# Self attention: the next batch's norm is transposed and modulated in place in steps 7 to 10 and split in steps 15 to 18, and the values are projected first

**Trace summary.** How to read it: one execution, slowest core, us unless ns; L and a number is a source line. 1 busy time by engine, 2 the same in 40 slices (tenths; PEclk the granted TensorE clock), 3 DMA queues, 4 the chain that set the end, 5 groups by cost and what they waited for, 6 DMA issues and landing times. The chain is left out here.

```text
span 2708.2 us, 45389 instructions
## 1 busy us (share of the span) xinstructions
PE 2485.3 (92%) x13712; PEld 1858.5 (69%) x13712; DVE 1555.7 (57%) x4076; ACT 1262.4 (47%) x2712; POOL 999.8 (37%) x1234
## 2 busy tenths in 40 slices
PE   7789999768999999999998699999699999999997
PEld 4367676456776767767675467776478888888886
DVE  3168787556666566666665377777455424442442
ACT  1155555248687777868777345454241111111110
POOL 0024444336666566665665224444301101110111
PEclk9889999979999999999999889999899999999999
DMA  9511221243232332323232212212232001100100
GB/s 274 147 64 57 79 76 57 76 132 93 77 86 73 95 98 62 106 67 93 71 93 79 67 56 69 97 66 85 73 115 78 20 31 50 51 19 32 50 35 16
DMA packets 129476, 207.43 MB, mean 77 GB/s; under 512 B 39902, under 2 KB 40671, under 8 KB 129263
## 3 DMA queue, kind: packets, MB, share of 16 engines
q1 hardware_dynamic: 119023, 171.36, 22.0%
q0 software_dynamic: 10240, 33.56, 3.3%
HBM read 115.87 MB, written 38.65 MB: 57 GB/s over the span
## 5 line engine op out<-in xcount | busy, mean ns | idle before, releaser
L1374 DVE CUSTOM_DVE_ANT_0 s_scores<-s_ps_score,s_mask_add 128x512 f32<-128x512 f32 x512 | 334.3, 687 | 276.6 <-PE s_ps_score L1443 273.0
L1258 POOL TENSOR_SCALAR s_probs<-s_probs,s_inv 128x512 f32<-128x512 f32 x512 | 348.4, 693 | 310.6 <-DVE s_inv L1381 309.2
L1301 ACT ACTIVATE s_probs<-s_scores,s_low_score 128x512 f32<-128x512 f32 x512 | 366.1, 717 | 83.0 <-DVE s_low_score L1374 64.2
L1623 ACT ACTIVATE m_hid<-m_ps_hid,m_b 128x512 f32<-128x512 f32 x128 | 88.3, 690 | 572.8 <-PE m_ps_hid L104 535.5
L1310 ACT COPY s_probs_t<-s_ps_turn 128x512 f32<-128x512 f32 x512 | 271.5, 581 | 138.6 <-PE s_ps_turn L1453 138.6
L798 POOL TENSOR_TENSOR x_probs<-x_probs,x_inv 128x308 f32<-128x308 f32 x256 | 194.7, 764 | 328.1 <-DVE x_inv L906 326.5
L1453 PEld LDWEIGHTS s_ps_turn<-ident,s_probs 128*128 128x128 f32 x2048 | 236.1, 143 | 109.2 <-issue 58.0
L1453 PE MATMUL s_ps_turn<-ident,s_probs 128*128 128x128 f32 x2048 | 275.7, 279 | 37.3 <-ACT s_probs_t L1310 37.3
L850 ACT ACTIVATE x_probs<-x_scores 128x308 f32<-128x308 f32 x256 | 118.0, 461 | 333.3 <-DVE x_scores L916 332.2
L1651 DVE CAST m_hh<-m_hid 128x512 fp32r<-128x512 f32 x128 | 54.3, 424 | 371.9 <-ACT m_hid L1623 371.9
L1595 POOL TENSOR_TENSOR m_res<-m_res,m_gated 128x512 f32<-128x512 f32 x32 | 41.4, 1295 | 486.0 <-DVE m_gated L1664 485.4
(11 more groups left out here) (165 smaller groups left out, 5356.1 us busy)
## 6 DMA issues: line engine op xcount, KB each, us to landing
s_stack<-s_high_part SPq DMA_DIRECT2D x512, 64.0 KB, 2.0
x_after_cross<-x_res POOLq DMA_DIRECT2D x64, 256.0 KB, 2.3
norm_x<-x_after_cross SPq DMA_DIRECT2D x16, 1024.0 KB, 8.0
s_stack<-s_with_cos SPq DMA_DIRECT2D x256, 64.0 KB, 2.0
p_w<-L_xcond_adaLN_W SPq DMA_DIRECT2D x9, 1024.0 KB, 14.5
norm_x<-x SPq DMA_DIRECT2D x8, 1024.0 KB, 5.4
x_res<-x SPq DMA_DIRECT2D x8, 1024.0 KB, 5.1
s_res<-x_after_cross SPq DMA_DIRECT2D x8, 1024.0 KB, 6.8
```

Of the source, the lines that this page charges most:

```text
L1258: pool.tensor_scalar(tile, tile, inv[:, n % PR:n % PR + 1], 0.0, ALU.mult, ALU.add).then_inc(probs_done.sem, 1)
L1301: act.activation(probs[:, n % PR, :], scores[:, n % 2, :], ACT.Exp, bias=low_score[:, n % PR:n % PR + 1], scale=-1.0, accum_out=sums[:, n ...
L1374: dve.tensor_tensor_reduce(scores[:, n % 2, :], score_ps[n % 2][:, :], mask_add[:, 2 * half + n % 2, :], 1.0, BIG, ALU.add, ALU.min, low_s ...
```

**Old kernel.**

| what | value |
|---|---|
| median of 3 runs | 2709.57 us (2706.79 to 2710.13) |
| the profiled execution, its own time | 2709.89 us |
| its span | 2708.2 us, mean granted clock 0.96 |
| busy over the span | PE 92%, DVE 57%, ACT 47%, POOL 37% |
| self attention | about 543 to 1524 us of the span |
| PE waits in 640 to 1420 us | on `s_probs_t` (ACT) for transposes 26.4 us in 14 waits; for `attend` 4.3 us in 10; before scores, "issue", 4.1 us in 2; on `s_xl` 0.4 us |
| ACT, one instruction | exp 717 ns, copy of transposed probabilities 581 ns, modulation 791 ns, rounding 0.62 us |
| DVE, one instruction | mask 687 ns, remainder 692 ns, rope multiply 691 ns, shuffle 740 ns |
| granted clock in 872 to 880 us | 0.83, then 0.50; PE busy 1.67 and 4.00 us of 4 |
| stack DMAs of one group | 24 issues between 900.24 and about 915.5 us, landing 2.0 us after issue |
| last batch, no work for a next one, 1420 to 1500 us | PE busy 65.17 us of 80, granted clock 1.00 |

**Task.**

```python
x_norm = _ln(x, norm1_w) * (1 + sc_msa) + sh_msa          # per batch
t = (x_norm[:, :n] @ qkv_W).reshape(b, n, 3, H, HD)       # and the same for the other half
q, k, v = _apply_rope(t[:, :, 0]), _apply_rope(t[:, :, 1]), t[:, :, 2]
self_out = softmax(mask(q @ k.T / sqrt(HD))) @ v @ attn_out_W
x = x + g_msa * self_out
```

**Change tried.** The four transposes of the next batch's norm move from steps 14 to 17 to steps 7 to 10, statistics to 0 and 2, and normalisation to 3 and 5. ScalarE writes the modulated result back over `x` in place of the buffer `full`; the rounding to `xh` and the remainder `xl` become operations of their own, in steps 15 to 17 (ScalarE, behind `head`) and 16 to 18 (VectorE, ahead of `head`). The dense products of the next batch start with the two values, in 17, 18, 20 and 21; the first query and key follow in 22 to 25 (before: 19 to 22). The splits behind them move from 24 and 25 to 26 and 27, and those of the batch's last group from 16 and 17 to 18 and 19. Query and key 2 and 3 stay in 27 to 30. `gated` gets a buffer of its own, and the weights are loaded values first.

```diff
-DENSE_NEXT = {19: [("qk", 0, 0)], 20: [("qk", 0, 1)], 21: [("qk", 1, 0)], 22: [("qk", 1, 1)],
-              23: [("value", 0, 0)], 24: [("value", 0, 1)], 25: [("value", 1, 0)], 26: [("value", 1, 1)],
+DENSE_NEXT = {17: [("value", 0, 0)], 18: [("value", 0, 1)], 20: [("value", 1, 0)], 21: [("value", 1, 1)],
+              22: [("qk", 0, 0)], 23: [("qk", 0, 1)], 24: [("qk", 1, 0)], 25: [("qk", 1, 1)],
               27: [("qk", 2, 0)], 28: [("qk", 2, 1)], 29: [("qk", 3, 0)], 30: [("qk", 3, 1)]}
-STATS_AT, APPLY_AT = (4, 6), (11, 12)
-TURN_AT = (14, 15, 16, 17)
-SPLIT_NOW = {0: 2, 1: 3, 8: 4, 9: 5, 16: 6, 17: 7}
-SPLIT_NEXT = {24: 0, 25: 1}
+STATS_AT, APPLY_AT = (0, 2), (3, 5)
+TURN_AT = (7, 8, 9, 10)
+HIGH_AT, LOW_AT = (15, 15, 16, 17), (16, 16, 17, 18)
+SPLIT_NOW = {0: 2, 1: 3, 8: 4, 9: 5, 18: 6, 19: 7}
+SPLIT_NEXT = {26: 0, 27: 1}
...
-        gate, gated = sb("gate", [P, D]), full
+        gate, gated = sb("gate", [P, D]), sb("gated", [P, 2, D])
...
-                   -SCALE if j == 0 else 1.0) for j in range(3) for c in range(KC)]
+                   -SCALE if j == 0 else 1.0) for j in (2, 0, 1) for c in range(KC)]
...
+        def full(ch):
+            return bf["x"][:, :, ch * P:(ch + 1) * P]
...
+                        for ch in range(KC):
+                            if LOW_AT[ch] == n:
+                                norm_low(b + 1, ch)
...
                     head(b, n)
+                    if after:
+                        for ch in range(KC):
+                            if HIGH_AT[ch] == n:
+                                norm_high(b + 1, ch)
...
-                act.activation(full[:, ch % 2, :], dense[ch % 2][:, :], ACT.Identity, bias=bf["mod"][:, 1, ch, :],
-                               scale=bf["mod"][:, 0, ch, :]).then_inc(act_dense.sem, 1)
-                act.wait_ge(act_dense.sem, act_dense.at(b, ch + 1))
-                act.copy(xh[:, ch, :], full[:, ch % 2, :]).then_inc(nm.high.sem, 1)
+                act.activation(full(ch), by_tile(dense[ch % 2][:, :]), ACT.Identity, bias=bf["mod"][:, 1, ch, :],
+                               scale=bf["mod"][:, 0, ch, :]).then_inc(norm_full.sem, 1)
+
+            def norm_high(b, ch):
+                if ch == 0:
+                    act.wait_ge(dense_mm.sem, dense_mm.at(b, 0))
+                act.wait_ge(norm_full.sem, norm_full.at(b, ch + 1))
+                act.copy(by_tile(xh[:, ch, :]), full(ch)).then_inc(nm.high.sem, 1)
...
+            def norm_low(b, ch):
+                dve.wait_ge(nm.high.sem, nm.high.at(b, ch + 1))
+                dve.tensor_tensor(by_tile(xl[:, ch, :]), full(ch), by_tile(xh[:, ch, :].bitcast(F32)), ALU.subtract).then_inc(nm.low.sem, 1)
...
             def dense_part(b, kind, i, half):
-                u = DENSE.index((kind, i))
+                if (kind, i) == ("value", 0):
+                    pe.wait_ge(nm.low.sem, nm.low.at(b, 2 * half + 2))
                 if half == 0:
-                    if u == KC:
-                        pe.wait_ge(nm.low.sem, nm.low.at(b, KC))
```

More of the change, by code:

```diff
@@ L1020 @@
 ROT = [(d + HD // 2) % HD for d in range(HD)]
-DENSE = [("norm", n) for n in range(KC)] + [("qk", 0), ("qk", 1), ("value", 0), ("value", 1), ("qk", 2), ("qk", 3),
-                                            ("value", 2), ("value", 3)] + [("qk", n) for n in range(4, 8)]
+DENSE = [("value", 0), ("value", 1), ("qk", 0), ("qk", 1), ("qk", 2), ("qk", 3), ("value", 2), ("value", 3)] + [("qk", n) for n in range(4, 8)]
 DENSE_NOW = {0: [("value", 2, 0)], 1: [("value", 2, 1)], 2: [("value", 3, 0), ("value", 3, 1)],
@@ L1061, in self_phase @@
         stored = count("stored", TT, 16, base=0)
-        dense_mm = count("dense_mm", 16)
-        act_dense = count("act_dense", 8)
+        dense_mm, value_out = count("dense_mm", 12), count("value_out", KC)
+        norm_mm, norm_full = count("norm_mm", KC), count("norm_full", KC)
         cos_done, shuffled = count("cos_done", 8), count("shuffled", 8)
@@ L1077, in self_phase @@
         wo = sb("wo", [P, KC, D])
-        full = sb("full", [P, 2, S])
         xh, xl = sb("xh", [P, KC, S], F32R), sb("xl", [P, KC, S], F32R)
@@ L1096, in self_phase, with by_tile, schedule @@
         chunks = [(w_qkv[c * P:(c + 1) * P, j * D:(j + 1) * D], wh[:, c, j * D:(j + 1) * D], wl[:, c, j * D:(j + 1) * D],
-                   -SCALE if j == 0 else 1.0) for j in range(3) for c in range(KC)]
+                   -SCALE if j == 0 else 1.0) for j in (2, 0, 1) for c in range(KC)]
         wt = Weights(nc, ctx, "s", probs, PR, chunks)
-        def schedule(eng, weights, lag, head, tail, attend, att_out, dense_part, dense_out, norm_in, norm, norm_out, qk_split, project, project_out):
+        def full(ch):
+            return bf["x"][:, :, ch * P:(ch + 1) * P]
+        def by_tile(ap):
+            return ap.rearrange("p (t n) -> p t n", t=TT)
+        def schedule(eng, weights, lag, head, tail, attend, att_out, dense_part, dense_out, norm_in, norm, norm_out, norm_high, norm_low, qk_split, project, project_out):
             def late(b, par, table, n):
@@ L1119, in entry @@
                         if n - 1 in TURN_AT:
-                            norm_out(b + 1, TURN_AT.index(n - 1), b)
+                            norm_out(b + 1, TURN_AT.index(n - 1))
+                        for ch in range(KC):
+                            if LOW_AT[ch] == n:
+                                norm_low(b + 1, ch)
                     if n % HG == 0 and n >= ATT_LAG + 1:
@@ L1151, in schedule @@
                 if n in TURN_AT:
-                    norm_out(0, TURN_AT.index(n), None)
+                    norm_out(0, TURN_AT.index(n))
+            for ch in range(KC):
+                norm_high(0, ch)
+                norm_low(0, ch)
             weights(0, 3 * KC)
@@ L1186, in load_x @@
             def load_x(b):
-                wait_apart(sp, act_dense.sem, act_dense.at(b, KC - 8))
+                wait_apart(sp, nm.low.sem, nm.low.at(b, 0))
                 sp.dma_start(bf["x"][:, :, :], row(src, b)).then_inc(nm.x_in.sem, 16)
@@ L1209, in entry @@
                 else:
-                    sp.wait_ge(act_dense.sem, act_dense.at(B, KC - 8))
+                    sp.wait_ge(nm.low.sem, nm.low.at(B, 0))
                     sp.wait_ge(stored.sem, stored.at(0, TT))
@@ L1266, in project_out @@
                 pool.dma_start(row(dst, b)[:, t, :], res[:, t, :]).then_inc(stored.sem, 16)
-            schedule(pool, nothing, 1, nothing, tail, nothing, nothing, nothing, dense_out, norm_in, norm, nothing, nothing, nothing, project_out)
+            schedule(pool, nothing, 1, nothing, tail, nothing, nothing, nothing, dense_out, norm_in, norm, nothing, nothing, nothing, nothing, nothing, project_out)
             pool.wait_ge(stored.sem, stored.at(B - 1, TT))
@@ L1272, in _, with norm_out @@
         def _(act):
-            for q in (act_dense, exped, turned_out, att_out):
+            for q in (norm_full, value_out, exped, turned_out, att_out):
                 act.sem_inc(q.sem, q.credit)
-            def norm_out(b, ch, prev):
+            def norm_out(b, ch):
                 if ch == 0:
                     act.wait_ge(nm.mod_done.sem, nm.mod_done.at(b, 1))
[L1279 to L1284, removed]
-                act.activation(full[:, ch % 2, :], dense[ch % 2][:, :], ACT.Identity, bias=bf["mod"][:, 1, ch, :],
-                               scale=bf["mod"][:, 0, ch, :]).then_inc(act_dense.sem, 1)
-                act.wait_ge(act_dense.sem, act_dense.at(b, ch + 1))
-                act.copy(xh[:, ch, :], full[:, ch % 2, :]).then_inc(nm.high.sem, 1)
+                act.wait_ge(norm_mm.sem, norm_mm.at(b, ch + 1))
+                act.activation(full(ch), by_tile(dense[ch % 2][:, :]), ACT.Identity, bias=bf["mod"][:, 1, ch, :],
[5 more added lines that the diff above has]
+                act.copy(by_tile(xh[:, ch, :]), full(ch)).then_inc(nm.high.sem, 1)
             def dense_out(b, kind, t, par):
@@ L1293, in dense_out @@
                     act.wait_ge(dense_mm.sem, dense_mm.at(b, u + 1))
-                    act.copy(vals[par][:, t, :], dense[u % 2][:, :]).then_inc(act_dense.sem, 1)
+                    act.copy(vals[par][:, t, :], dense[u % 2][:, :]).then_inc(value_out.sem, 1)
             def head(b, s):
@@ L1316, in attended_out @@
                 act.copy(att[:, slot // 2, half:half + S // 2], att_ps[:, 0:S // 2]).then_inc(att_out.sem, 1)
-            schedule(act, lambda a, b: wt.high(act, a, b), LAG, head, tail, nothing, attended_out, nothing, dense_out, nothing, nothing, norm_out, nothing, nothing, nothing)
+            schedule(act, lambda a, b: wt.high(act, a, b), LAG, head, tail, nothing, attended_out, nothing, dense_out, nothing, nothing, norm_out, norm_high, nothing, nothing, nothing, nothing)
         @block.vector
@@ L1339, in norm_in @@
                     of = 0 if isinstance(b, int) and b == B else b
-                    mod_copy(dve, nm, bf, mod, of, b, act_dense, act_dense.at(b, KC - 8))
```

(42 more changed lines are left out.)

**Forecast.** TensorE was taken to bound the phase. A gain of 2 us a batch against a loss of 4 to 6 us gave about 20 us more over seven batches: 2729 us, range 2700 to 2750.

**After the run.** Run time went up by 1.4%.

The changed kernel takes 2747.21 us, the median of 4 runs (2745.33 to 2752.36), against 2708.83 us before: the ratio is 1.0145, 95% interval 1.0128 to 1.0163, so it is 38 us slower. The profiled execution took 2752.36 us with a span of 2750.7 us, the slowest of the four; it stands 42.5 us over the span of before.

A forecast was written before the change was run, and what follows sets the result against it.

The forecast's parts named there:

- The DMAs' distance from the split: After a split, queries' DMAs land at 9.2 us, keys' at 16.9 us; before the change keys have 0.5 us to spare.
- The price of these waits: With later splits VectorE waits ahead of its masks; TensorE loses 4 us a batch and some clock, 4 to 6 us.
- The slack of some 3 us: VectorE's own slack at the later splits' waits, some 3 us, beyond which TensorE loses time.
- A gain of 2 us a batch in steps 15 to 24: Hole of steps 17 and 18, 7.3 us a batch: little idle, perhaps half the clock's part won, 2 us a batch.
- the last remainder: In steps 16 to 18, the last remainder holds the second half of value 0; total idle about 3.5 us.
- The ring of mask, exps, rounding and remainder: Each of steps 16 to 18 takes some 3.3 us in this ring, where TensorE needs 1.4 to 2.7 us.
- The last group's stack: Split in step 18, it has about 1 us too little time before step 24.
- The way to a faster time, 2692 us: Hole of steps 17 and 18 closes wholly, 50 us; stack's waits cost 32 us without clock; chance of faster 0.2.

**Why the prediction came out right in its direction and low in its size.**

**Main cause.** The change makes the split of the next batch's first query and key two steps later (26 and 27, not 24 and 25), so that less time lies between the splits and the rope multiplies of steps 29 and 31, which overwrite what the stack's DMAs still read. VectorE waits for these DMAs, 58.6 us in seven batches where it was 1.0 us, and it does so ahead of its masks, which TensorE needs. Steps 28 to 32 grew by 37.8 us over seven batches; everything from step 0 to 28 by 0.4 us. With half of the DMAs left out the changed kernel took 2702.7 us, 44 us less; with the splits one step earlier 2720.4 us, 27 us less; and the later splits alone, put on the kernel before, cost 19 us. The changed kernel's waits are longer than with the later splits alone, 58.6 against 44.9 us: its split ends 1.1 us later, beside an addition on POOL, and without a dense half in step 26 the multiply comes 0.8 us sooner. With these longer waits TensorE fell to its lower clock in steps 28 to 32 of six of seven batches, where with the later splits alone it fell in none. How much of this either of the two does was not measured.

**The DMAs' distance from the split: right; the keys' short in four of seven batches.** The prediction took from the stretch ahead of the first batch that the queries' DMAs have landed 9.2 us and the keys' 16.9 us after the split, and that only 0.5 us was to spare for the keys. In the changed kernel the queries' wait ended 9.2 us behind the split in five batches and 9.8 and 10.6 us in two; the keys' 17.0 us in three and 17.6 to 18.3 us in four.

**The price of these waits, 4 us a batch and some clock, in all 4 to 6 us: right.** Steps 28 to 32 grew by 5.4 us a batch (37.8 / 7), clock included. The slack of some 3 us that the prediction gave VectorE was right too: with the splits one step earlier it still waited 3.1 us a batch for the DMAs, and these steps grew by 0.14 us a batch. In the changed kernel's batch 2 TensorE was busy 1.26 of 4 us, and ran at 0.50 of its clock afterwards, 0.63 us a matmul and not 0.39. The granted clock was 0.98 in the 4 us of this gap, 0.50 and 0.67 in the next two stretches of 4 us, then 1.00. The Trainium skill (TensorE: Matmul & The Clock Gate, Part 1: The HAM clock gate) says that the throttled state is the default one and that activity releases it. The trace agrees: the clock was the lower one after the gap, and it came back while TensorE was busy, for 3.75 and 4.00 us of those two stretches.

**A gain of 2 us a batch in steps 15 to 24: the step that failed.** In the kernel before, TensorE has a hole in steps 17 and 18: it waits for ScalarE and then runs at its lower clock. The prediction counted part of this wait, and half of that slow time, as won. By the starts of the scores, steps 0 to 28 sum to 0.4 us more than before over seven batches, not 14 us less. Two things made this. The gain in steps 15 to 24 themselves was half as large: they are 8.5 us shorter over seven batches, an estimated 6.7 us or 1.0 us a batch when the work that moved in and out is priced by the steps that lost it. And the prediction put the steps ahead of 15 at nothing, and 27 too, but steps 0 to 2 grew by 7.7 us and step 27 by 1.9 us. In steps 0 to 2 TensorE now waits 4.2 us for VectorE's masks, where it had no such wait; what holds those masks was not taken apart.

In the old hole TensorE waited 1.59 and 2.18 us for ScalarE and then ran at a clock of 0.50. In the changed kernel it waits up to 1.7 us for the last remainder, as the prediction had it, and in batch 2 the stretch behind it shows a clock of 0.61:

```profile
888.00:892.00 4.00, 3.45 (x17) 2.24 (x16) 2.05 (x7) 3.59 (x10) 1.95 (x4) 1.00 0.00 2
892.00:896.00 4.00, 2.79 (x7) 2.11 (x8) 3.08 (x9) 2.91 (x7) 0.90 (x2) 0.61 0.01 4
```

So the clock could still fall, but it fell for a shorter time: steps 19 to 24 ran at a mean clock of 0.84 to 0.96 by batch before, and at 0.97 to 1.00 in the changed kernel. Most of what failed is thus not the clock.

The 14 us are most of the 18 us by which 2729 us was too low. The start adds something: the values are projected first, so the first query is split later, 1.9 us when counted from the last matmul of the phase ahead. From that matmul to the first scores it is 54.4 us, against 52.6 us before. The other 1.0 us of the 2.8 us by which these scores are late lies ahead of the changed phase, where runs of one and the same order differ by 5 us.

**The ring of mask, exps, rounding and remainder, each waiting for the one ahead of it: right as part of what holds steps 15 to 19, but little of the loss.** With the remainder behind the mask, so that VectorE waits no more, the kernel took 2745.0 us, only 2 us less, and TensorE's own wait for the remainders rose from 11.8 to 19.2 us: the wait moved to another engine. Without nearly all of the work of rounding and remainder, steps 15 to 19 took 15.7 us less in the changed kernel and 8.1 us less in the kernel before, and came out alike (90.1 and 89.3 us over seven batches). The whole kernels took only 7.4 and 6.4 us less. In the changed kernel TensorE then waited 6.0 us, not 1.1 us, for the last group's stack, and so lost again part of what it had won.

**The last group's stack, forecast about 1 us too late for step 24: right in kind, smaller.** Step 23, at whose end TensorE waits for this stack, grew from 33.1 to 36.0 us over seven batches, 0.4 us a batch, and was back at 33.1 us with half of the DMAs left out. It is not in every batch: in batch 2 the last DMA of the group was issued at 910.28 us, and the scores of step 24 started at 913.47 us with no wait.

**The way to a faster time, 2692 us,** asked for the hole of steps 17 and 18 to close wholly. Even with half of the stack's DMAs left out the kernel stood at 2702.7 us.

**What to carry to other kernels.**

When a producer is moved later in a software pipeline, measure two distances: to its consumer, and to the next write of the buffer that its transfer still reads. Here the second had 0.5 us to spare, and the profile before shows it as no more than 1.0 us of wait in seven batches. A wait by an engine that is only 57% busy costs the bottleneck engine what exceeds the first engine's slack, if it stands ahead of work that the bottleneck engine needs. Here 3.1 us of waits a batch cost 0.14 us, 6.4 us cost 2.7 us, and 8.4 us cost 5.4 us, of which part is the clock.

**What the runs showed of the hardware.**

The 24 DMAs of 64 KB leave SyncE 0.6 us apart, so a group takes 15 us to issue, while each lands 2.0 us after its issue. So the issue of the DMAs, one behind the other, sets when a stack is ready. With 12 DMAs in place of 24 the keys' landed 9.3 us behind the first split, not 16.9 us, and the kernel took 44 us less. No run here changed the size of a DMA.

The remainder of the split takes 0.69 us, but 1.67 us where POOL's addition runs beside it (921.16 to 922.52 us, the remainder from 921.40 to 923.07 us), and the first stack DMA waits for it:

```profile
921.16 1.36 POOL L1268 TENSOR_TENSOR s_with_cos<-s_with_cos,s_swapped 128x512 f32<-128x512 f32 x1
```

The Trainium skill (SBUF — State Buffer, Who interferes with whom) says that a VectorE instruction with two SBUF inputs contends with a GpSimd instruction that reads SBUF, and calls the port pair that they share an exclusive lock. The trace agrees: if the remainder does its 0.69 us only when the addition has ended at 922.52 us, it ends at 923.2 us, and it ended at 923.07 us.
